# Down projection of a feed-forward layer: rounding and squaring over two blocks of inner units at a time, with two places for the squared values

### What is the reference?

```python
def _fp8_matmul(x2d, w):
    scale_x = jnp.maximum(jnp.max(jnp.abs(x2d)) / FP8_MAX, 1e-06)
    scale_w = jnp.maximum(jnp.max(jnp.abs(w)) / FP8_MAX, 1e-06)
    x8 = (x2d / scale_x).astype(jnp.float8_e4m3fn)
    w8 = (w / scale_w).astype(jnp.float8_e4m3fn)
    out = jnp.matmul(x8.astype(x2d.dtype), w8.astype(x2d.dtype).T)
    return out * (scale_x * scale_w)
...
h = _fp8_matmul(x2d, w_fc)             # 2048 tokens x 2048 inner units
h = jnp.square(jax.nn.relu(h))
out = _fp8_matmul(h, w_proj)           # the down projection
...
x = x + _L1_ffn_ref(_layernorm(x, axis=-1), L1_ffn_w_fc, L1_ffn_w_proj)
```

### What was edited?

The passes of VectorE and ScalarE go over two blocks at a time (2 x 1024 elements of a partition), with a single block at both ends of each half: steps of 1, 2, 2, 2, 2, 2, 2, 2, 1 blocks. u has two places of two blocks instead of four of one, so it takes the same memory; h8 has two places of two blocks. SL, which is also the start value of h_ready, is 2. The loops of ScalarE and TensorE are unrolled.

```diff
@@ -2341,14 +2341,16 @@
     WIDTH = 1024
     NB = WIDTH // P
     HALVES = TOK // WIDTH
-    SL = 4
+    SL = 2
+    STEPS = [(0, 1)] + [(f, 2) for f in range(1, FFC - 1, 2)] + [(FFC - 1, 1)]
+    NS = len(STEPS)
     BIG = 2.0 ** 20
     LEAST = 2.0 ** 14
     with ExitStack() as stack:
         m = Names(nc, stack, "down")
         w8 = m.sb("w8", [P, FFC, C], BF16)
-        h8 = [m.sb(f"h8{j}", [P, WIDTH], BF16) for j in range(2)]
-        u = [m.sb(f"u{j}", [P, WIDTH], F32) for j in range(SL)]
+        h8 = [m.sb(f"h8{j}", [P, 2, WIDTH], BF16) for j in range(2)]
+        u = [m.sb(f"u{j}", [P, 2, WIDTH], F32) for j in range(SL)]
         h_top = m.sb("h_top", [P, 1], F32)
         h_scale = m.sb("h_scale", [P, 1], F32)
         inv = m.sb("inv", [P, 1], F32)
@@ -2365,6 +2367,11 @@
         x_ready = m.sem("x_ready")
         stored = m.sem("stored")
 
+        def rows(half, g):
+
+            f, width = STEPS[g]
+            return R[:, f:f + width, half * WIDTH:(half + 1) * WIDTH], width
+
         with nc.Block() as block:
             @block.sync
             def _(sp):
@@ -2388,34 +2395,34 @@
                 done.mark(dve.tensor_tensor(s2[:, :], h_scale[:, :], scales[:, 1:2], ALU.mult))
                 done.wait()
 
-                def shifted(half, f, j):
-
-                    n = half * FFC + f
-                    v = R[:, f, half * WIDTH:(half + 1) * WIDTH]
+                def shifted(half, g):
+
+                    n = half * NS + g
+                    v, width = rows(half, g)
                     dve.wait_ge(v_ready, n + 1)
-                    dve.scalar_tensor_tensor(v, u[j][:, :], LEAST, v, ALU.max, ALU.add).then_inc(t_ready, 1)
-
-                def rounded(half, f, j):
-                    n = half * FFC + f
-                    v = R[:, f, half * WIDTH:(half + 1) * WIDTH]
+                    dve.scalar_tensor_tensor(v, u[n % SL][:, :width, :], LEAST, v, ALU.max, ALU.add).then_inc(t_ready, 1)
+
+                def rounded(half, g):
+                    n = half * NS + g
+                    v, width = rows(half, g)
                     dve.wait_ge(t_ready, n + 1)
                     dve.wait_ge(h_used, n + 1)
-                    dve.scalar_tensor_tensor(h8[j % 2][:, :], u[j][:, :], LEAST, v,
+                    dve.scalar_tensor_tensor(h8[n % 2][:, :width, :], u[n % SL][:, :width, :], LEAST, v,
                                              ALU.max, ALU.subtract, reverse1=True).then_inc(h_ready, 1)
 
                 def add_sums(half):
                     for i in range(NB):
                         if i == 0:
-                            dve.wait_ge(h_used, FFC * (half + 1) + LEAD)
+                            dve.wait_ge(h_used, NS * (half + 1) + LEAD)
                         xt = X[:, half * NB + i, :]
                         dve.scalar_tensor_tensor(xt, bank[i][:, :], s2[:, 0:1], xt, ALU.mult, ALU.add).then_inc(x_ready, 1)
 
                 for half in range(HALVES):
-                    shifted(half, 0, 0)
-                    for f in range(FFC):
-                        if f < FFC - 1:
-                            shifted(half, f + 1, (f + 1) % SL)
-                        rounded(half, f, f % SL)
+                    shifted(half, 0)
+                    for g in range(NS):
+                        if g < NS - 1:
+                            shifted(half, g + 1)
+                        rounded(half, g)
                     add_sums(half)
 
             @block.scalar
@@ -2425,28 +2432,28 @@
                 act.wait_ge(root_ready, 1)
                 act.activation(root[:, 1:2], root[:, 0:1], ACT.Copy, scale=BIG ** 0.5).then_inc(root_ready, 1)
                 act.wait_ge(root_ready, 2)
-                with act.Fori(0, HALVES) as half:
-                    with act.Fori(0, FFC // SL) as f4:
-                        for j in range(SL):
-                            f = SL * f4 + j
-                            r = R[:, f, bass.ds(half * WIDTH, WIDTH)]
-                            act.wait_ge(h_ready, half * FFC + f + 1)
-                            act.activation(u[j][:, :], r, ACT.Square, scale=root[:, 1:2])
-                            act.activation(r, r, ACT.Square, scale=root[:, 0:1]).then_inc(v_ready, 1)
+                for half in range(HALVES):
+                    for g in range(NS):
+                        n = half * NS + g
+                        r, width = rows(half, g)
+                        act.wait_ge(h_ready, n + 1)
+                        act.activation(u[n % SL][:, :width, :], r, ACT.Square, scale=root[:, 1:2])
+                        act.activation(r, r, ACT.Square, scale=root[:, 0:1]).then_inc(v_ready, 1)
 
             @block.tensor
             def _(pe):
                 pe.sem_inc(h_used, LEAD)
                 pe.wait_ge(w_loaded, 16)
-                with pe.Fori(0, HALVES) as half:
-                    for f in range(FFC):
-                        n = half * FFC + f
+                for half in range(HALVES):
+                    for g, (f0, width) in enumerate(STEPS):
+                        n = half * NS + g
                         pe.wait_ge(h_ready, n + 1 + SL)
-                        for i in range(NB):
-                            if f == 0:
-                                pe.wait_ge(x_ready, half * NB + i + 1)
-                            ins = pe.matmul(bank[i][:, :], h8[f % 2][:, i * P:(i + 1) * P], w8[:, f, :],
-                                            start=(f == 0), stop=(f == FFC - 1))
+                        for f in range(f0, f0 + width):
+                            for i in range(NB):
+                                if f == 0:
+                                    pe.wait_ge(x_ready, half * NB + i + 1)
+                                ins = pe.matmul(bank[i][:, :], h8[n % 2][:, f - f0, i * P:(i + 1) * P], w8[:, f, :],
+                                                start=(f == 0), stop=(f == FFC - 1))
                         ins.then_inc(h_used, 1)
```

### What does the profiler show before the change?

How to read it: one execution, slowest core, us unless ns; L and a number is a source line. 1 busy time by engine, 2 the same in 40 slices (tenths; PEclk the granted TensorE clock), 3 DMA queues, 4 the chain that set the end, 5 groups by cost and what they waited for, 6 DMA issues and landing times. The chain is left out here.

```text
span 1715.7 us, 32463 instructions
## 1 busy us (share of the span) xinstructions
PE 1378.1 (80%) x8400; PEld 736.3 (43%) x8401; DVE 1189.7 (69%) x2257; ACT 984.7 (57%) x1843; POOL 707.1 (41%) x569
## 2 busy tenths in 40 slices
PE   4969945599788897048999999999999998418677
PEld 2534445244333333015555555555555555203322
DVE  6996756778533331937887788778877877585698
ACT  3655655232222323548777777777777777255775
POOL 1007756530288860745643464336533631041000
PEclk9759955799899999569999999999999999858888
DMA  4118820653499996945655565556555555200111
GB/s 178 46 58 315 286 99 0 226 184 98 125 263 277 261 229 158 251 97 104 126 124 103 104 128 117 104 105 129 122 103 101 102 104 105 80 0 0 49 49 49
DMA packets 416523, 221.33 MB, mean 129 GB/s; under 512 B 369617, under 2 KB 381905, under 8 KB 412754
## 3 DMA queue, kind: packets, MB, share of 16 engines
q1 hardware_dynamic: 401266, 159.11, 40.3%
q0 software_dynamic: 8432, 49.29, 8.5%
q10 hardware_dynamic: 6768, 12.32, 2.4%
HBM read 85.26 MB, written 45.61 MB: 76 GB/s over the span
## 5 line engine op out<-in xcount | busy, mean ns | idle before, releaser
L1916 ACT ACTIVATE att_prob<-att_s,att_low 128x512 f32<-128x512 f32 x256 | 184.3, 720 | 165.9 <-DVE att_low L1983 165.2
L1992 DVE SCALAR_TENSOR_TENSOR att_p<-att_prob,att_inv,att_p 128x512 bf16<-128x512 f32 x256 | 230.2, 899 | 5.7 <-ACT att_p L1923 1.8
L1800 PE MATMUL att_bank_q<-xnT,wq_hi 128*128 (+1 forms) x512 | 174.5, 384 | 70.1 <-ACT L1880 70.1
L1983 DVE CUSTOM_DVE_ANT_0 att_s<-att_bank_s,att_nmask 128x512 f32<-128x512 f32 x256 | 175.5, 686 | 56.3 <-PE att_bank_s L1821 54.0
L1835 PE MATMUL att_bank_o<-att_pT,att_V_hi 128*128 128x128 bf16 x2048 | 200.2, 220 | 3.5 <-DMA att_pT<-att_p 3.5
L1835 PEld LDWEIGHTS att_bank_o<-att_pT,att_V_hi 128*128 (+1 forms) x2048 | 168.4, 98 | 64.4 <-DMA att_pT<-att_p 5.4
L1835 PE MATMUL att_bank_o<-att_pT,att_V_lo 128*128 128x128 bf16 x1024 | 185.7, 220 | 0.0
L1923 ACT ACTIVATE att_p<-att_prob,att_inv 128x512 bf16<-128x512 f32 x256 | 181.0, 707 | 0.4 <-DVE att_inv L1988 0.4
L2072 POOL TENSOR_TENSOR att_q_lo<-att_qf,att_q_hi 128x512 bf16<-128x512 f32 x64 | 74.5, 1165 | 255.8 <-ACT att_q_hi L1910 255.8
L1077 PE MATMUL routed_gate_up<-routed_w_hi,routed_xT 128*128 x376 | 116.1, 391 | 24.3 <-DMA routed_xT<-slot_rows 15.7
L1821 PE MATMUL att_bank_s<-KT_hi,att_q_hi 128*128 (+1 forms) x256 | 97.6, 381 | 14.9 <-DVE att_low L1983 14.8
(11 more groups left out here) (321 smaller groups left out, 3493.2 us busy)
## 6 DMA issues: line engine op xcount, KB each, us to landing
w_first<-w_table POOLq DMA_DIRECT2D x8, 1536.0 KB, 10.0
routed_w_f<-w_table POOLq DMA_DIRECT2D x8, 1536.0 KB, 9.0
slot_rows<-kv_zeros SPq DMA_DIRECT2D x47, 256.0 KB, 4.9
slot_out<-routed_y ACTq DMA_DIRECT2D x47, 256.0 KB, 3.8
ff<-w_ff SPq DMA_DIRECT2D x16, 512.0 KB, 5.5
shared_ff<-w_ff SPq DMA_DIRECT2D x32, 256.0 KB, 4.0
X<-x SPq DMA_DIRECT2D x4, 1024.0 KB, 9.3
wkv_v<-ctx_t SPq DMA_DIRECT2D x16, 256.0 KB, 2.6
```

Source lines behind the costliest of these rows:

```text
L1800: ins = pe.matmul(bank_q[h % 2][:, :], wq[a][:, g % 2 * KC + k, h * HD:(h + 1) * HD], xnT[:, c * KC + k, bass.ds(b * S, S)], start=(k == 0 ...
L1916: act.activation(prob[N % SLOTS_P][:, :], s[N % SLOTS_S][:, :], ACT.Exp, scale=-1.0, bias=low[:, N:N + 1], accum_out=total[:, N:N + 1]).th ...
L1983: dve.tensor_tensor_reduce(s[N % SLOTS_S][:, :], bank_s[N % 2][:, :], nmask[:, N % TPB, :], 1.0, 3.0e38, ALU.add, ALU.min, low[:, N:N + 1] ...
L1992: dve.scalar_tensor_tensor(p[N % SLOTS_P][:, 1, :], prob[N % SLOTS_P][:, :], inv[:, N:N + 1], p[N % SLOTS_P][:, 0, :], ALU.mult, ALU.subtr ...
```

### How fast was the old version?

| | before |
|---|---|
| median of three runs | 1742.56 us (1721.71 to 1747.89) |
| profiled execution, its own time | 1718.44 us |
| its span | 1715.7 us |
| granted TensorE clock, mean of the span | 0.894 |
| first square of the down projection starts | 1619.49 us |
| VectorE busy in the whole span | 1189.7 us (69%) |
| ScalarE busy in the whole span | 984.7 us (57%) |
| TensorE (matmul) busy in the whole span | 1378.1 us (80%) |

### What happened to the run time?

Run time went up by 3.4%.

| | before | after | ratio after to before |
|---|---|---|---|
| median | 1733.99 us (1721.71 to 1747.89, 4 runs) | 1790.71 us (1782.04 to 1812.17, 4 runs) | 1.0335 (1.0201 to 1.0468) |
| profiled execution | 1718.44 us | 1812.17 us | |
| first square of the stage to the end of the span | 1619.49 to 1715.7 = 96.2 us | 1659.17 to 1810.6 = 151.4 us | |

The account below looks back on a forecast made before the run. VectorE set the down projection's pace before; afterwards ScalarE and VectorE would alternate. Fourteen double steps at 4.35 us more add 61 us to 1742.6, giving 1803, leaned to 1800 us, range 1779 to 1817.

Parts of the forecast that it names:

- the two engines would take turns: Down projection: ScalarE's squares for g+2 need rounded(g) finished, VectorE wants shifted(g+2) next; about 8.9 us a double step, 4.54 before.
- The unchanged time that the prediction held possible: Down projection: squares for g+2 finish under VectorE's passes, only 2 us of overheads come off, 1740 us; within 2% chance 0.05.
- The length of a step: Down projection double step: ScalarE at most 4.2 us, handoffs 0.1 to 0.2 us each way, VectorE 2.20 + 2.28: about 8.9 us.
- The sum: Whole kernel: 4.35 us more for each of 14 double steps, 61 us, added to 1742.6 us gives 1803 us.
- The count of the steps: Down projection: seven double steps in each half, 14 in all, each charged 4.35 us more.
- The gain of fewer passes: VectorE, down projection: two 1024 passes take 2.27 us, one 2048 pass about 2.20; 28 passes give back some 2 us.
- The longer batch at the end of each half: TensorE, end of each half: step seven brings 16 matmuls at once, at most 2 us more per half.
- a lean downwards: Whole kernel: earlier times lie 26 us apart and the profiled one was 1718, so 1803 us was lowered to 1800.
- The base: Whole kernel before the change: 1742.6 us, to which the 61 us were added.

### Why was the prediction right?

- **That the two engines would take turns was right, and it is the main cause.** The reasoning: with four places of u ScalarE could run ahead; with two, the squares of the second next step need the place that `rounded` has just been reading, and VectorE, which always issues the next `shifted` before the current `rounded`, wants exactly these squares next. In the trace after, VectorE waits 57.3 us for squares in the down projection, 4.1 before; the stage grew from 96.2 to 151.4 us and the kernel by 56.7 us (ratio 1.0335, 1.0201 to 1.0468). With the number of places alone cut from four to two, in the kernel before, the stage took 168.2 us (kernel 1802.8 us); with a third place given to the changed kernel, for which half of the weights were left out and the other half used twice, it took 98.8 us; with two places and wide passes kept, but no pass issued ahead, 96.6 us. So it is neither the width nor the two places, but two places under an order that reads one step ahead. The unchanged time that the prediction held possible, with the squares done under VectorE's passes, came only with the third place or without the pass issued ahead.
- **The length of a step was right in kind and 0.45 us too long.** It was put at 8.9 us: at most 4.2 for the squares, 0.1 to 0.2 for each handoff, 4.5 for the two passes. It measured 8.45: the first double square starts 1.91 us before the second, which takes 1.99, so 3.90; the handoffs are 0.03 us each; the two passes take 4.49. The sum used twice the pace of the 1024 wide squares as a bound, and a wide square is cheaper than two narrow ones. So a full step was priced at 4.35 us more than before and costs 8.45 - 4.54 = 3.91; over 14 steps that is 6.2 us.
- **The count of the steps was not quite right.** The sum charged 14 full steps. In the trace VectorE waits 3.96 us twelve times; the last wait of each half is for the squares of a single block and lasts 2.25 us. These fourteen waits make 52.0 us, 3.4 us less than fourteen full ones. At the start of the stage it waits 5.3 us for the first squares, where the kernel before waited 4.1 us. Together these are the 53.2 us more of waiting for squares.
- **The gain of fewer passes was small, as forecast, and less than half of it reached the busy time.** It was put at 2 us. After a 2048 wide pass of VectorE the next can start 2.20 to 2.21 us later, where two narrow ones took 2.27. But VectorE's busy time in the stage fell by only 0.9 us (83.8 to 82.9), as in each turn the second pass runs to its end (2.28 us) with no other behind it. The Trainium skill ("Perfetto Trace Analysis", section "Optimizing Scalar/DVE Operations") gives about 60 ns of overhead per instruction for VectorE on SBUF; the 0.07 us saved here is close to it.
- **The longer batch at the end of each half was seen, bounded by 2 us and left out of the sum; it is 1.72 us.** The last 24 matmuls take 5.35 us, 16 took 3.63, twice: 3.4 us that the sum lacked. That this cancelled about half of the excess in the step's length is luck; the stage grew by 55.2 us where 61 were forecast.
- **Where the rest of the gap to the forecast comes from.** The sum gave 1803 us, 1800 us were forecast after a lean downwards, and 1790.7 were measured. The base was taken as 1742.6 us; with a fourth run its median is 1734.0, 8.6 us lower. The forecast rise of 61 us against the measured 56.7 is the smaller part of the difference.

### What carries over to other kernels?

Count buffers against the order in which the consumer works: a consumer that issues its first pass on step g+1 before its last pass on step g holds two places at once, so the producer can overlap only with a third. Halving the count of places to double their size keeps the memory the same and can turn a pipeline into turn-taking; the price is then the whole of the engine that used to be hidden, here 3.9 us a step, against 0.07 us a pass of overhead saved. Where memory has no third place, dropping the look-ahead gives nearly all of it back (here a stage of 96.6 us instead of 151.4).

### What did the runs show of the hardware that was not expected?

- Doubling a ScalarE square to 2048 elements saves more than doubling a VectorE pass. Starts of unblocked 1024 wide squares lie 1.04 us apart; those of 2048 wide ones, in the kernel with three places of u, 1.89 us (1624.87 to 1626.76): 0.19 us saved by joining two. The Trainium skill ("Perfetto Trace Analysis", section "Optimizing Scalar/DVE Operations") gives about 93 ns of overhead per instruction for ScalarE on SBUF; the 0.19 us measured here is twice that. These squares also take their scale from a column in SBUF; no run here varies that.
- From the end of `rounded` to the square that it releases 0.18 to 0.20 us pass where ScalarE's loops are kept (1638.63 to 1638.81 with two places and narrow passes, 1645.07 to 1645.27 in the kernel before), and 0.03 us where they are unrolled (1693.96 to 1694.00 after the change; a 1024 wide square also starts 0.03 us behind, 1719.33 to 1719.36). These kernels differ in more than the loop, and no run isolates it; on the path, once per block, it is worth 28 x 0.15 = 4.2 us in the kernel with two places and narrow passes.
- With no pass issued ahead, `rounded` reads what the `shifted` just before it wrote, waits for its end and starts 2.32 us after it (1663.00 to 1665.32). In the changed kernel, where it need not wait for that pass, it starts 2.21 us after it (1697.93 to 1700.14): the dependence costs 0.11 us.
- TensorE's granted clock was 1.00 in the steady stretch of the kernel before (1635 to 1657 us), where TensorE waited 0.37 us between batches, and 0.80 on the mean after the change (1685 to 1720 us), where it waited 2.0 to 4.8 us between batches. Sixteen matmuls took 5.31 us at 1702.48, at a granted clock of 0.68 and after a wait of 4.8 us, against 3.63 at 1.00. VectorE never waited for them there.
